# Context and bias columns loaded transposed, first splits redistributed, first keys of batch 1 in the accumulator banks

### Which function is being tuned?

```python
def _cross_attention(q_in, kv_in, wq, bq, wk, bk, wv, bv, wo, bo, bias_k, bias_v):
    qh = (q_in @ wq + bq).reshape(b, q_len, H, K)
    kh = (kv_in @ wk + bk).reshape(b, t, H, K)
    vh = (kv_in @ wv + bv).reshape(b, t, H, K)
    kh = jnp.concatenate([kh, jnp.broadcast_to(bias_k, (b, 1, H, K))], axis=1)
    vh = jnp.concatenate([vh, jnp.broadcast_to(bias_v, (b, 1, H, K))], axis=1)
    logits = jnp.einsum('bqhk,bthk->bhqt', qh, kh) / scale
    weights = jax.nn.softmax(logits, axis=-1)
    ctx = jnp.einsum('bhqt,bthk->bqhk', weights, vh).reshape(b, q_len, H * K)
    return ctx @ wo + bo

x = x + _cross_attention(_layer_norm(x, ln1_scale, ln1_offset), ctx, wq1, ...)
x = x + _cross_attention(_layer_norm(x, ln2_scale, ln2_offset), ctx, wq2, ...)
h = _layer_norm(x, ln_mlp_scale, ln_mlp_offset)
return x + (gelu(h @ w_fc1 + b_fc1) @ w_fc2 + b_fc2)
```

### What does the change do?

The host hands over the context as [batch, 128 channels, tokens], the bias vectors as columns, and each 256 KB part of a weight as one contiguous block. The transposes of context and biases on TensorE are gone; ScalarE and VectorE split the context from SBUF. The loads have another order. In the prologue the first weights' high parts are made on GpSimd (keys, queries) and ScalarE (values), all three low parts on VectorE; the second batch's layer norm is applied on GpSimd. Both heads of the first keys are computed side by side; those of batch 1 go to the accumulator banks (numbers 6 and 7), stay there until VectorE has split them in the first step, and only then are the accumulators cleared. The second values are projected before the queries. There are nine instead of three matmuls of zeros at the start.

```diff
-V_BANKS = {..., "prologue": [3, 5], "between": [3, 0]}
-K_BANKS = {..., "prologue": [5, 4, 0, 1]}
+V_BANKS = {..., "prologue": [3, 1], "between": [3, 0]}
+K_BANKS = {..., "prologue": [5, 4, 6, 7]}
...
-WARM_UP, KEEP_WARM = 5, 2
+WARM_UP, KEEP_WARM = 9, 2
...
+        ring += acc
...
 # SyncE: loads
-            for b in range(BATCH):
-                sp.dma_start(c_raw[:, CTB * b:CTB * (b + 1), :], ctx_in[b].rearrange("(p t) d -> p t d", t=CTB)).then_inc(c_loaded[b], LOAD)
-                if b == 0:
-                    load_wk(0)
-                    sp.dma_start(head_rows[:], head_rows_in).then_inc(rows_loaded, LOAD)
-                    sp.dma_start(dim_rows[:], dim_rows_in).then_inc(rows_loaded, LOAD)
-            for b in range(BATCH):
...
-            load_wv(0)
+            load_wk(0)
+            load_c(0, 0)
+            load_c(0, 1)
+            load_value_weight(0)
+            load_x(0)
+            sp.dma_start(all_cols[:], cols_in).then_inc(cols_loaded, LOAD)
             load_wq(0)
-            load_wo(0)
-            sp.dma_start(out_rows[:], ...)
+            load_c(1, 0)
+            load_c(1, 1)
+            load_vrows(0)
+            load_x(1)
             sp.wait_ge(wk_split, 1)
             load_wk(1)
             sp.wait_ge(wv_split, 1)
+            sp.wait_ge(vbias_ready, 1)
             load_wv(1)
             sp.wait_ge(wq_split, 1)
             load_wq(1)
+            load_wo(0)
+            sp.dma_start(out_rows[:], ...)
...
 # GpSimd
-            split_wk(0)
...
+            pool.wait_ge(wk_loaded, LOAD)
+            pool.tensor_scalar(wk_hi[:], wk_raw[:], 1.0, 0.0, ALU.mult, ALU.add).then_inc(wk_rounded, 1)
...
                 if layer == 0:
+                    pool.wait_ge(wq_loaded, LOAD)
+                    pool.tensor_scalar(wq_hi[:], wq_raw[:], 1.0, 0.0, ALU.mult, ALU.add).then_inc(wq_rounded, 1)
                     inverse_deviation(0, 0)
+                    pool.wait_ge(z_ready, QTB)
                     value_bias(0)
-                    split_wv(0)
-                    split_wq(0)
                     inverse_deviation(0, 1)
-                    pool.wait_ge(z_ready, QT)
+                    late_z()
                     pool.wait_ge(k_filled, NK)
                     split_wk(1)
                     split_late_h(0)
...
 # ScalarE
                 if layer == 0:
-                    round_k(0, 1, "prologue")
-                    round_k(0, 2, "prologue")
                     drain_h(0, 0)
                     round_h(0, 0)
+                    round_k(0, 2, "prologue")
                     round_k(0, 3, "prologue")
-                    round_v(0, 0)
                     round_first_q(0, 0, 0, layer)
                     round_first_q(0, 1, 0, layer)
                     drain_h(0, 1)
                     round_h(0, 1)
+                    round_v(0, 0)
                     round_v(0, 1)
...
+            round_c(0, 0)
+            round_c(0, 1)
+            act.wait_ge(wv_loaded, LOAD)
+            act.activation(wv_hi[:], wv_raw[:], ACT.Copy).then_inc(wv_rounded, 1)
             act.wait_ge(cols_ready, 1)
             round_k(0, 0, "prologue")
+            round_c(1, 0)
+            round_c(1, 1)
+            round_k(0, 1, "prologue")
...
 # VectorE
-            split_c(0)
-            split_c(1)
...
+            first_rest(wk_raw, wk_hi, wk_lo, wk_rounded, wk_split)
+            split_c(0, 0)
+            split_c(0, 1)
+            first_rest(wv_raw, wv_hi, wv_lo, wv_rounded, wv_split)
             stats(0, 0)
-            split_c(2)
-            split_c(3)
+            first_rest(wq_raw, wq_hi, wq_lo, wq_rounded, wq_split)
             dve.wait_ge(cols_ready, 1)
...
                     standardise(0, 0)
+                    split_c(1, 0)
+                    split_c(1, 1)
                     stats(0, 1)
                     split_k(0, 0, where)
+                    split_h(0, 0)
+                    dve.wait_ge(vbias_ready, 1)
+                    sum_v(0, 0, where)
+                    sum_v(0, 1, where)
                     split_k(0, 1, where)
-                    split_k(0, 2, where)
-                    split_h(0, 0)
-                    dve.wait_ge(wv_split, 1)
-                    sum_v(0, 0, where)
-                    standardise(0, 1)
-                    split_k(0, 3, where)
                     split_first_q(0, 0, 0, layer)
                     split_first_q(0, 1, 0, layer)
-                    sum_v(0, 1, where)
...
                 shifts(pair, 1, 1)
+                if layer == 0:
+                    split_k(0, 2, "prologue")
+                    split_k(0, 3, "prologue")
                 split_first_q(pair, 0, 1, layer)
...
 # TensorE
+            def first_keys(b):
+                part = slice(b * CLEN, (b + 1) * CLEN)
+                tiles = [(ring[K_BANKS["prologue"][2 * b + h]][:], slice(h * HD, (h + 1) * HD)) for h in range(2)]
+
+                def rest(c):
+                    for out, heads in tiles:
+                        last = pe.matmul(out, wk_hi[:, c, heads], cT_lo[:, c, part], start=False, stop=c == DC - 1)
+                        if c == DC - 1:
+                            last.then_inc(k_filled, 1)
+
+                for c in range(DC):
+                    if b == 0 and c == 0:
+                        pe.wait_ge(wk_rounded, 1)
+                    pe.wait_ge(cT_rounded, DC * b + c + 1)
+                    for out, heads in tiles:
+                        pe.matmul(out, wk_hi[:, c, heads], cT_hi[:, c, part], start=c == 0, stop=False)
+                    if b == 0 and c == 0:
+                        pe.wait_ge(wk_split, 1)
+                    for out, heads in tiles:
+                        pe.matmul(out, wk_lo[:, c, heads], cT_hi[:, c, part], start=False, stop=False)
+                    pe.wait_ge(cT_split, DC * b + c + 1)
+                    rest(c)
...
                 if layer == 0:
-                    transpose_z(0, 0, where)
-                    project_k(3, where)
+                    first_keys(0)
                     pe.wait_ge(wv_split, 1)
                     project_v(0, where)
+                    project_v(1, where)
+                    pe.wait_ge(ident_ready, 2)
+                    transpose_z(0, 0, where)
+                    first_keys(1)
...
                 scores(0, 1, "first")
                 pe.wait_ge(q_split, NQ * (pair + layer + 1))
                 pe.wait_ge(v_summed, NV * pair + 2)
+                pe.wait_ge(k_split, NK * pair + 2)
                 scores(1, 0, "first")
-                pe.wait_ge(k_split, NK * (pair + 1))
+                if layer > 0:
+                    pe.wait_ge(k_split, NK * (pair + 1))
                 scores(1, 1, "first")
...
                 project_v(2, "first")
-                if layer > 0:
-                    for b in range(BATCH):
-                        clear_acc(layer, b)
+                if layer == 0:
+                    pe.wait_ge(k_split, NK)
+                for b in range(BATCH):
+                    clear_acc(layer, b)
...
-            keep_warm(WARM_UP - BATCH)
-            for b in range(BATCH):
-                clear_acc(0, b)
-            pe.wait_ge(ident_ready, 2)
...
-            transpose_c(0)
-            pe.wait_ge(rows_loaded, 2 * LOAD)
-            pe.transpose(ring[4][:, 0:P], head_rows[:], ident[:])
-            pe.transpose(ring[4][:, P:P + 20], dim_rows[:], ident[0:20, 0:20]).then_inc(cols_filled, 1)
-            first_keys()
-            transpose_c(1)
-            pe.wait_ge(cols_copied, 2)
-            project_k(1, "prologue")
-            late_keys(2)
+            keep_warm(WARM_UP)
```

More of the change, by code:

```diff
@@ L50 @@
 C_BANKS = {"step": [2, 0, 2, 5], "last": [2, 1, 0, 2], "own": [4, 1, 3, 4]}
-V_BANKS = {"first": [None, None, 3, 0], "step": [5, 4, 0, 1], "last": [5, 0, 1, 3], "prologue": [3, 5], "between": [3, 0]}
-K_BANKS = {"first": [4, 1, 5, 3], "step": [1, 3, 2, 3], "last": [2, 2, 1, 5], "prologue": [5, 4, 0, 1]}
+V_BANKS = {"first": [None, None, 3, 0], "step": [5, 4, 0, 1], "last": [5, 0, 1, 3], "prologue": [3, 1], "between": [3, 0]}
+K_BANKS = {"first": [4, 1, 5, 3], "step": [1, 3, 2, 3], "last": [2, 2, 1, 5], "prologue": [5, 4, 6, 7]}
 FIRST_Q_BANKS = [2, 4]
@@ L163, in hidden @@
             return part[:, n % (NG // 2) * QLEN:(n % (NG // 2) + 1) * QLEN]
-        c_loaded = [sem(f"c_loaded{b}") for b in range(BATCH)]
+        c_loaded = [sem(f"c_loaded{j}") for j in range(BATCH * DC)]
         x_loaded = [sem(f"x_loaded{b}") for b in range(BATCH)]
-        rows_loaded, out_rows_loaded = sem("rows_loaded"), sem("out_rows_loaded")
+        cols_loaded, out_rows_loaded = sem("cols_loaded"), sem("out_rows_loaded")
         wq_loaded, wk_loaded, wv_loaded, wo_loaded = (sem(f"w{n}_loaded") for n in "qkvo")
+        vrows_loaded, vbias_ready = sem("vrows_loaded"), sem("vbias_ready")
         wq_split, wk_split, wv_split, wo_split = (sem(f"w{n}_split") for n in "qkvo")
@@ L174, in build_program @@
```

(114 more changed lines are left out.)

46 lines of the change are left out of this document (26 added, 20 removed).

### What did one profiled run look like?

How to read it: one execution, slowest core, us unless ns; L and a number is a source line. 1 busy time by engine, 2 the same in 40 slices (tenths; PEclk the granted TensorE clock), 3 DMA queues, 4 the chain that set the end, 5 groups by cost and what they waited for, 6 DMA issues and landing times.

```text
span 495.1 us, 11021 instructions
## 1 busy us (share of the span) xinstructions
PE 489.4 (99%) x3228; PEld 443.8 (90%) x3228; DVE 391.4 (79%) x911; ACT 331.3 (67%) x727; POOL 414.4 (84%) x387
## 2 busy tenths in 40 slices
PE   8999999999999999999999999999999999999997
PEld 6888988999998998999988999989989999999997
DVE  4889877887878887866789878788878888767796
ACT  4777767677675866666486876758666777768542
POOL 4877989989898998997587989989989898999561
DMA  8434886756668586612114786685766566660001
GB/s 278 142 104 163 258 255 191 203 193 196 177 195 229 172 236 191 189 63 66 42 33 164 245 256 184 196 220 180 234 190 189 197 197 181 195 175 1 14 32 42
DMA packets 52901, 82.56 MB, mean 167 GB/s; under 512 B 5882, under 2 KB 33934, under 8 KB 52878
## 3 DMA queue, kind: packets, MB, share of 16 engines
q1 hardware_dynamic: 52878, 82.28, 54.6%
HBM read 53.42 MB, written 28.84 MB: 166 GB/s over the span
## 4 chain that ended last, share of the span: by engine, by line
PE 92%; DVE 3%; DMA 2%; ACT 1%; POOL 1%; issue 1%; SPq 0%; ACTq 0%; DVEq 0%; POOLq 0%
PE ring L1190 68%; PE ps_ctx L1190 11%; PE acc L1190 10%; PE ring L1236 1%; DMA probs<-ctx_in 1%; DMA wf_lo<-spill 1%; DMA spill<-blocks 1%; DVE pT_lo L891 0%; PE ring L1545 0%; SPq L271 0%; PE ring L1273 0%; DVE k_lo L826 0%; DVE z_sb L952 0%; DVE h_lo L972 0%; POOL wf_lo L354 0%
## 5 line engine op out<-in xcount | busy, mean ns | idle before, releaser
L906 DVE TENSOR_REDUCE row_max<-ring 128x1 f32<-128x512 f32 x112 | 76.1, 688 | 27.3 <-PE ring L1190 27.1
L635 ACT ACTIVATE probs<-ring,shift 128x512 f32<-128x512 f32 x112 | 76.5, 683 | 19.0 <-DVE shift L911 18.8
L415 POOL TENSOR_TENSOR v_lo<-v_sum,v_hi 128x512 fp32r<-128x512 f32 x64 | 82.8, 1297 | 2.6 <-ACT v_hi L585 2.6
L869 DVE STREAM_TRANSPOSE blocks<-probs 128x512 f32<-128x512 f32 x108 | 70.1, 687 | 4.6 <-POOL probs L422 4.3
L422 POOL TENSOR_SCALAR probs<-probs,inv 128x512 f32<-128x512 f32 x80 | 55.5, 699 | 19.6 <-DVE inv L919 19.4
L427 POOL TENSOR_TENSOR pT_lo<-wf_lo,pT_hi 128x1024 fp32r<-128x1024 f32 x28 | 67.1, 2417 | 0.0
L1190 PE MATMUL ring<-pT_lo,v_hi 128*128 128x256 f32 x208 | 58.4, 281 | 0.2 <-DVE pT_lo L891 0.2
L567 ACT ACTIVATE k_hi<-ring,cols 128x512 fp32r<-128x512 f32 x57 | 37.8, 689 | 30.5 <-PE ring L1190 30.4
L1190 PE MATMUL ring<-pT_hi,v_lo 128*128 128x256 f32 x208 | 58.0, 279 | 0.0
L1190 PE MATMUL ring<-pT_hi,v_hi 128*128 128x256 f32 x208 | 58.0, 279 | 0.0
L1190 PE MATMUL ring<-wv_lo,cT_hi 128*128 128x256 f32 x196 | 54.8, 280 | 0.0
(11 more groups left out here) (208 smaller groups left out, 1632.0 us busy)
## 6 DMA issues: line engine op xcount, KB each, us to landing
spill<-blocks SPq DMA_DIRECT2D x54, 512.0 KB, 2.9
wf_lo<-spill SPq DMA_DIRECT2D x112, 128.0 KB, 3.3
wf_hi<-spill SPq DMA_DIRECT2D x104, 128.0 KB, 3.2
wk_raw<-wk_in SPq DMA_DIRECT2D x17, 256.0 KB, 2.7
wq_raw<-wq_in SPq DMA_DIRECT2D x17, 256.0 KB, 3.7
wv_raw<-wv_in SPq DMA_DIRECT2D x16, 256.0 KB, 3.8
vrows<-vrows_in SPq DMA_DIRECT2D x16, 256.0 KB, 4.1
wo_raw<-wo_in SPq DMA_DIRECT2D x16, 256.0 KB, 2.7
```

The lines of the kernel that those rows point to most:

```text
L415: pool.tensor_tensor(v_lo[:, 2 * m:2 * m + 2, :], v_sum[:, m % 2, :].rearrange("p (t c) -> p t c", c=PW), v_hi[:, 2 * m:2 * m + 2, :].bitc ...
L635: act.activation(probs[:, u, q, :], ring[S_BANKS[where][QTB * u + q]][:], ACT.Exp, bias=shift[:, u, q:q + 1], scale=SCALE, accum_out=row_s ...
L869: last = dve.transpose(blocks[:, u % 2, :, :, q, :].rearrange("p g c b -> p c g b"), probs[:, u, q, :].rearrange("p (c g b) -> p c g b", g ...
L906: dve.reduce_max(row_max[:, u, q:q + 1], ring[S_BANKS[where][QTB * u + q]][:], AX_X).then_inc(max_done, 1)
```

### How fast was the old version?

| | |
|---|---|
| median of 3 runs (lowest, highest) | 497.06 us (496.65, 498.38) |
| the profiled execution's own time | 496.89 us |
| its span in the profile | 495.1 us |
| PE busy | 489.4 us (99%) |
| GpSimd (POOL) busy | 414.4 us (84%) |
| VectorE (DVE) busy | 391.4 us (79%) |
| ScalarE (ACT) busy | 331.3 us (67%) |
| share of PE in the chain that ended last | 92% |
| granted TensorE clock of the core | 1.0 |

### What was predicted before the run?

TensorE was taken to bound the loops, so only the start could change: first scores 2.1 us earlier, scores of batch 1 1.8 us earlier, carried to the end. 497.06 - 1.8 = 495.3 us, range 493.2 to 496.9.

### What happened to the run time?

The edit hardly moved the run time (-0.39%).

The kernel after took 495.67 us (median of 8 runs, 495.32 to 497.10), the kernel before 497.73 us in the runs beside it (496.65 to 499.57). The ratio is 0.9961, 95% interval [0.9948, 0.9975]: about 1.9 us faster.

A forecast was written before the change was run, and what follows sets the result against it.

The forecast's parts named there:

- sixteen transposes go, 1.94 us for eight: Prologue, TensorE: sixteen context transposes are removed, eight of which took 1.94 us, with the wait for 512 KB.
- VectorE starts at 3.9 us and its list stays nearly full, so the queries' input is ready 1.4 us earlier: Prologue: VectorE, idle until 6.02 us, begins near 3.9 us; queries' input ready at about 14.9 us, 1.4 us earlier.
- the first scores wait for the queries' low part only, at 17.6 us: End of prologue: with second values made ahead, first scores await only the queries' low part, about 17.6 us, 2.1 earlier.
- the first step costs 0.3 us of the lead: First step: two key splits, 1.41 us, 0.93 us fitting a gap; clearing in TensorE's idle stretch; gain 1.8 us remains.
- TensorE carries the gain to the end: Behind the scores of batch 1: TensorE is the bottleneck, so the 1.8 us gain lasts to the end.
- the first step loses 1.4 us of keys and more: Start and first step: VectorE's longer list starts late, losing 1.4 us of keys and 0.7 more: 499.2 us; slower 0.09.

### Why the prediction held in time, and where its steps missed

The forecast was 495.3 us, a gain of 1.8 us, made in the prologue and kept because TensorE is busy 99% of the span. Measured: a ratio of 0.9961 [0.9948, 0.9975], about 1.9 us. Direction and size came out, the size in part by luck: the scores of batch 1, where the forecast had its 1.8 us, came only 0.77 us earlier, and another 0.80 us came by 72 us from gaps that no step of the forecast held.

**The main cause: GpSimd no longer has the first big splits of weights ahead of and beside VectorE's work on the queries' input.** Before, GpSimd split the value and then the query weights, and its low part of the query weights ended at 15.66 us. VectorE's low part of the queries' input (two tiles) began beside it, and its first tile ended 0.28 us behind it, the second at 16.29 us. That VectorE alone was not the limit is shown by the kernel before with contiguous weight blocks: VectorE reached this input 0.61 us earlier, took 1.29 us for the first tile, and ended at 16.28 us again. In six kernels with this overlap VectorE began between 13.41 and 15.60 us, and in each the last tile that overlapped GpSimd's operation ended 0.28 us behind it. After, VectorE makes the low part of the query weights itself at 9.24 us in 0.69 us (GpSimd needs 1.29), GpSimd has only small operations when the queries' input is split, and that input ends at 15.12 us: 1.17 us earlier, and the first scores 1.33 us earlier (18.36 against 19.69). VectorE came to this stretch no sooner: its standardised tiles start at 10.93 us, against 10.89. They take 0.74 instead of 1.57 us, and the queries' input 0.75 instead of 1.01 us, together 1.09 us; between the two, VectorE has two context splits more and two key splits fewer, which nearly cancel. The Trainium skill, SBUF — State Buffer, section "SBUF: two separate sides", says that VectorE operations with two SBUF inputs and GpSimd operations that read SBUF share one port pair, held for a whole instruction. The trace agrees: the tile ends just behind GpSimd's split, whenever it began.

Two kernels show it from the other side. With the transposed context and enough zeros, but GpSimd's splits in place, VectorE reached the queries' input at 14.23 us, earlier than in the kernel after, and took 2.18 us for it instead of 0.75; the ratio was 0.9995 [0.9978, 1.0011]. With the whole change, but the query weights alone split on GpSimd again, the ratio went from 0.9961 to 0.9992 [0.9979, 1.0006], so without this part the rest gained nearly nothing. There the slowed tile cost no time at the first scores (18.44 us), as VectorE had come to it 0.96 us sooner; the loss came behind them, where GpSimd, ScalarE and VectorE in turn were about 0.7 us late and the scores of batch 1 started at 25.39 instead of 24.70 us. These 0.7 us are half of what the ratio lost; the other half no trace shows.

**Step "sixteen transposes go, 1.94 us for eight": missed.** Taking them away gained nothing by itself. With the context loaded transposed and nothing else changed the ratio was 0.9996 [0.9983, 1.0009], and with the clock kept up by more zeros 0.9995 [0.9978, 1.0011], first scores at 19.87 us. The transposes even kept TensorE at work: without them and without extra zeros it idled 2.11 us and ran 512-column matmuls 0.43 us apart up to about 12 us. The forecast left the clock out.

**Step "VectorE starts at 3.9 us and its list stays nearly full, so the queries' input is ready 1.4 us earlier": the start held, the list did not, and the input came 1.17 us earlier for another reason.** VectorE started at 4.12 us, but stood idle 1.42 us and 1.00 us ahead of the queries' input and 0.80 us and 0.68 us behind it, so that the early start was used up by 10.9 us. The second piece of context, the third load issued, was ready for ScalarE only at 6.15 us, while 1.32 MB had moved by 6 us for 0.79 MB in the first three loads, so loads issued behind it had moved too. The step's own terms do not give 1.4 us either: starting 2.1 us sooner and three weight splits of 0.69 us cancel, and the pair of standardised tiles that went to GpSimd stood behind the queries' input before (16.94 us), so it freed nothing ahead of it. What did free time there, two key splits that moved behind that input and the shorter operations once GpSimd was out of the way, the forecast did not name.

**Step "the first scores wait for the queries' low part only, at 17.6 us": the wait held, the time was 0.76 us too early.** The low part waited 0.80 us for its high part on ScalarE, its first tile ended at 18.26 us, and the first scores started at 18.36 us. With the keys of batch 1 split in the prologue the same tile ended at 18.66 and the scores started at 18.76 us.

**Step "the first step costs 0.3 us of the lead": mis-sized.** The forecast gave two key splits 1.41 us, less 0.93 us of idle time, which is 0.48 and not the 0.3 us by which it let the lead fall from 2.1 to 1.8, and it put clearing the accumulators at nothing. Measured, the lead fell by 0.56 us, from 1.33 to 0.77. The two causes overlap: VectorE's key splits ended at 24.07 us and its first tile of the queries' low part behind them at 24.47 us; TensorE's two clearing matmuls began at 24.13 us, behind the key splits, and had the scores start at 24.70 us. So without the clearing the scores could have started at most about 0.2 us earlier (an estimate from these times).

**Step "TensorE carries the gain to the end": held in the main, and there was more.** The lead grew from 0.87 to 1.57 us between 45 and 72 us, as two gaps of TensorE vanished (0.48 and 0.40 us between matmuls instead of 0.23), and was 1.24 us at the last matmul. This was not foreseen. It goes with the context: in the seven kernels with the transposed context, the kernel after among them, the stretch from the scores of batch 1 to 72 us was 0.7 to 1.0 us shorter than before, and in the three others it was within about 0.1 us of before or longer. In the kernel before and in those three, SyncE took 2.93 to 3.60 us to issue four reloads near 40.5 us, and 1.73 to 2.28 us in the seven. These are single traces, one of each kernel. The layout of the weights is ruled out (weights strided again: 0.9967 [0.9954, 0.9981], gaps still gone), and so is the step from one to two pieces per partition of the context (2 KB pieces in rows: 2.97 us for the four issues). What in the transposed context does it stays open. How much of a shift at the start reaches the median is not shown either: with four more zeros in the kernel before the last matmul of the profiled execution came 1.57 us later, but the ratio was 1.0006 [0.9992, 1.0019], which is under 1 us even at its upper end.

**The rival "the first step loses 1.4 us of keys and more":** the two key splits took 1.40 us and did stand ahead of the queries' low part, but the whole first step cost 0.56 us of lead, as VectorE had been idle for most of that time before. Splitting them in the prologue instead made the first scores 0.40 us and the scores of batch 1 0.15 us later, ratio 0.9974 [0.9963, 0.9985], which overlaps that of the whole change.

### What carries over to other kernels?

Before crediting work taken off an engine, ask what ends last at the next join: here the join hung on a VectorE operation that could not end before a GpSimd one, and taking transposes from TensorE gave nothing by itself. Making VectorE earlier gave nothing either while GpSimd was still at its split. Price what an edit moves as well as what it removes, and look whether two moved pieces overlap: two key splits and two clearing matmuls moved into the first step and together took 0.56 us of the lead. Where a change removes TensorE's first work, look at the spacing of its next matmuls, not only at the idle time.

### What did the runs show of the hardware?

- VectorE's float32 subtraction of a 128x256 tile from two SBUF inputs took 417 ns alone and up to 1502 ns beside GpSimd's low part of a 128x512 split; in six traces the last such tile ended 0.28 us behind GpSimd's operation, whenever it began. GpSimd was slowed too in the kernel after: the value bias took 1.73 us beside VectorE's context splits and 0.74 us in before.
- Standardising two 128x256 tiles took 0.74 us on VectorE and 2.44 us on GpSimd.
- TensorE's first matmuls were 0.43 us apart (the 1.2 GHz level) in every kernel. With five matmuls of zeros and then 2.11 us of idle time they stayed so up to about 12 us, although TensorE was then busy; with three and then 1.95 us of idle time in another kernel, up to 8.4 us. The granted clock column said 1.00 both times.
- SyncE took 1.2 to 1.9 us longer for the same four DMA issues in some kernels (2.93 to 3.60 against 1.73 us), and a load issued third was ready only at 6.15 us, when 1.3 MB had moved for 0.79 MB in the first three.
